# State sums and their blends: interleaved with other stages, or three groups in a row

### Which function is being tuned?

```python
ctx = causal_ema(x, tau_ctx)
wg = sigmoid(einsum('btc,ec->bte', concat([x, ctx]), Wg) + bg)
gated = x * wg
h1 = gelu(einsum('btc,hc->bth', x, Wn1) + bn1)
mod = 0.5 + sigmoid(einsum('bth,dh->btd', h1, Wn2) + bn2)
traces = vmap(lambda tau, m: causal_ema(gated * m[..., None], tau))(tau_raws, moveaxis(mod, -1, 0))
temporal = einsum('dbtc,dc->btc', traces, softmax(blend, axis=0))
gate = sigmoid(einsum('btc,ec->bte', temporal, Wtemp) + btemp)
soma = gelu(einsum('btc,ec->bte', x, Wsoma) + bsoma)
out = einsum('btc,ec->bte', soma * gate, Wout)
x = x + layernorm(out) * gamma + beta
# second layer: per sequence, the weights of its language
h = relu(x @ W1[lang] + b1[lang]); x = x + layernorm(x + h @ W2[lang] + b2[lang]) * gamma[lang] + beta[lang]
```

### Which lines change?

In each half of a pass, the three state groups on TensorE follow each other with no other stage between them, and so do the three blend groups on VectorE. The order of the ring's uses is changed to fit. The stages that stood between them come before or after. In the second half of the pass, `tail_w2` of half 1 now stands before the state groups and `front_soma` of half 1 behind all three; on VectorE `second_norm` of half 1 stands behind the three blends.

```diff
 DVE_FILLS = fills("""
-    lag0:0-1 modT:0 lag0:2-8 lag1:0-1 state0:0-1 lag1:2 state0:2-3 lag1:3 state0:4-5 lag1:4-6
-    state1:0-3 lag1:7 state1:4-5 lag1:8 carryT:0-2
+    lag0:0-1 modT:0 lag0:2-8 lag1:0-1 state0:0-5 lag1:2-6 state1:0-5 lag1:7-8 carryT:0-2
 """)
@@ TensorE, one_pass
                 heavy(lag_banks, 1, 0, 2)
                 front(front_mod)
                 front(front_gate, 0)
-                heavy(states, 0, 0)
+                for i in range(3):
+                    heavy(states, 0, i)
                 tail(tail_yT, 0)
-                heavy(lag_banks, 1, 2, 3)
-                heavy(states, 0, 1)
                 tail(tail_yT, 1)
-                heavy(lag_banks, 1, 3, 4)
+                heavy(lag_banks, 1, 2, 4)
                 front(front_gate, 1)
-                heavy(states, 0, 2)
                 tail(tail_w1)
                 heavy(lag_banks, 1, 4, 7)
                 front(front_soma, 0)
                 tail(tail_w2, 0)
                 heavy(carried, 0)
-                heavy(states, 1, 0)
                 tail(tail_w2, 1)
+                for i in range(3):
+                    heavy(states, 1, i)
                 front(front_soma, 1)
-                heavy(states, 1, 1)
-                heavy(lag_banks, 1, 7, 8)
-                heavy(states, 1, 2)
-                heavy(lag_banks, 1, 8, 9)
+                heavy(lag_banks, 1, 7, 9)
                 heavy(carried, 1)
@@ VectorE, one_pass
                 front(gate_scan, 0)
-                heavy(blended_states, 0, 0)
-                heavy(lag_products, 1, 2, 3)
-                heavy(blended_states, 0, 1)
+                for i in range(3):
+                    heavy(blended_states, 0, i)
                 front(gated_x, 0)
-                heavy(lag_products, 1, 3, 4)
+                heavy(lag_products, 1, 2, 4)
                 front(gate_scan, 1)
-                heavy(blended_states, 0, 2)
                 heavy(lag_products, 1, 4, 5)
                 front(gated_x, 1)
                 heavy(lag_products, 1, 5, 7)
                 tail(second_norm, 0)
-                heavy(blended_states, 1, 0)
+                for i in range(3):
+                    heavy(blended_states, 1, i)
                 tail(second_norm, 1)
-                heavy(blended_states, 1, 1)
                 tail(second_residual, 0)
-                heavy(lag_products, 1, 7, 8)
-                heavy(blended_states, 1, 2)
+                heavy(lag_products, 1, 7, 9)
                 tail(second_residual, 1)
-                heavy(lag_products, 1, 8, 9)
```

### What did one profiled run look like?

One profiled execution on the slowest core, in us unless ns is written; L12 is line 12 of the kernel. 1 busy time (PEld: TensorE's weight loads), 2 busy tenths in 40 slices (PEclk: granted clock), 3 DMA queues, 4 the chain that ended last, 5 costly groups with the idle time before them and its releaser, 6 DMA issues.

```text
span 888.7 us, 17604 instructions
## 1 busy us (share of the span) xinstructions
PE 804.1 (90%) x4809; PEld 594.1 (67%) x4809; DVE 650.0 (73%) x1425; ACT 329.6 (37%) x650; POOL 568.7 (64%) x639
## 2 busy tenths in 40 slices
PE   3699989999898998989899998999989899998973
PEld 1576767777576776767667685767758577776743
DVE  7775777877777785787778677776776778678744
ACT  4232443344244333424334351424324333341312
POOL 2384939577493956849386583956748395674823
PEclk9799999999999999999999999999999999999977
DMA  3204023131413313141331314223141321313231
GB/s 107 63 10 120 25 84 107 49 120 39 131 46 89 100 48 119 36 119 58 94 95 45 122 32 118 64 58 108 44 135 35 101 88 48 118 43 104 61 115 37
DMA packets 79017, 69.59 MB, mean 78 GB/s; under 512 B 40291, under 2 KB 66670, under 8 KB 78958
## 3 DMA queue, kind: packets, MB, share of 16 engines
q1 hardware_dynamic: 78814, 68.86, 26.5%
q10 hardware_dynamic: 144, 0.13, 0.1%
HBM read 60.57 MB, written 8.39 MB: 78 GB/s over the span
## 4 chain that ended last, share of the span: by engine, by line
PE 75%; DVE 15%; issue 7%; ACT 1%; DVEq 1%; DMA 0%; ACTq 0%
PE vbank L406 15%; PE xbank L406 10%; PE vbank L562 8%; PE abank L575 8%; PE xbank L513 7%; PE xbank L503 6%; PE vbank L435 5%; PE abank L534 4%; DVE blended L1077 4%; PE abank L406 3%; PE abank L522 2%; PE abank L463 2%; PE vbank L591 2%; PE xbank L546 2%; PE abank L492 2%
## 5 line engine op out<-in xcount | busy, mean ns | idle before, releaser
L867 POOL TENSOR_TENSOR temporal<-temporal,prod 128x480 f32<-128x480 f32 (+14 forms) x480 | 352.4, 734 | 217.9 <-DVE prod L973 180.2
L406 PE MATMUL vbank<-mods,lagw 128*128 128x512 f32 (+8 forms) x864 | 225.5, 377 | 15.3 <-ACT b1g L819 6.6
L406 PEld LDWEIGHTS vbank<-mods,lagw 128*128 128x128 f32 x864 | 141.9, 191 | 44.9 <-issue 27.9
L971 DVE TENSOR_TENSOR prod<-vbank,g 128x480 f32<-128x480 f32 (+7 forms) x256 | 136.7, 534 | 29.6 <-PE vbank L435 25.0
L1077 DVE TENSOR_TENSOR blended<-vbank,bw 128x512 f32<-128x512 f32 x192 | 122.8, 682 | 9.6 <-PE vbank L562 7.4
L562 PE MATMUL vbank<-grows,modrows 64*128 64x256 f32 x768 | 108.9, 402 | 3.9 <-DVE blended L1077 2.0
L406 PE MATMUL xbank<-xs,wg 128*128 128x512 f32 x384 | 100.4, 411 | 0.1
L562 PEld LDWEIGHTS vbank<-grows,modrows 64*128 64x128 f32 x768 | 66.1, 186 | 38.6 <-issue 23.0
L435 PE MATMUL vbank<-mod,lagw_far 128*128 128x32 f32 (+6 forms) x448 | 91.0, 285 | 0.0
L575 PE MATMUL abank<-blended,carrypow 128*32 128x256 f32 x768 | 68.3, 413 | 24.4 <-DVE blended L1077 24.4
L406 PEld LDWEIGHTS xbank<-xs,wg 128*128 128x128 f32 x384 | 71.3, 192 | 21.5 <-DVE y L1038 4.0
(11 more groups left out here) (118 smaller groups left out, 1177.5 us busy)
## 6 DMA issues: line engine op xcount, KB each, us to landing
rows<-in_rows SPq DMA_DIRECT2D x128, 192.0 KB, 3.4
w<-in_w SPq DMA_DIRECT2D x256, 64.0 KB, 2.7
xT<-in_xT SPq DMA_DIRECT2D x16, 512.0 KB, 3.7
xn<-in_x SPq DMA_DIRECT2D x16, 512.0 KB, 3.5
out_dram<-y SPq DMA_DIRECT2D x16, 512.0 KB, 3.1
blended<-in_wgT SPq DMA_DIRECT2D x1, 512.0 KB, 5.5
blended<-in_wsT SPq DMA_DIRECT2D x1, 256.0 KB, 5.3
wt<-in_wtT SPq DMA_DIRECT2D x1, 256.0 KB
```

The source lines that it names most:

```text
L406: last = pe.matmul(out, w(a), x(b), start=start and i == 0, stop=stop and i == 2)
L867: pool.tensor_tensor(to, to, frm, ALU.add).then_inc(lags_added, 1)
L971: last = dve.tensor_tensor(to[:, :, NK * j:T], bank[:, :, NK * j:T], g[s.par][:, e, :, 0:T - NK * j], ALU.mult)
```

### What were the times without the change?

| | |
|---|---|
| time, median of 3 runs | 882.79 us (882.76 to 883.22) |
| the profiled execution's own time | 890.74 us |
| its span | 888.7 us, mean granted clock 0.976 |
| TensorE matmul, busy | 804.1 us, 90% |
| VectorE, busy | 650.0 us, 73% |
| GpSimd, busy | 568.7 us, 64% |
| ScalarE, busy | 329.6 us, 37% |
| DMA moved | 69.59 MB, 78 GB/s |
| chain that ended last, by engine | PE 75%, DVE 15%, issue 7%, ACT 1%, DVEq 1% |

### What was predicted before the run?

TensorE was taken to bound most of the kernel, 90% busy. Loop edges, hidden longer stages and other passes summed to 5.0 - 6.5 + 1.5 = 0 us, giving 884 us, range 873 to 895.

### What happened to the run time?

New time over old: 1.0262, so slower.

| | before | after |
|---|---|---|
| median | 882.77 us (880.83 to 883.22, 4 runs) | 906.77 us (901.38 to 913.35, 4 runs) |
| span of the profiled execution | 888.7 us | 911.3 us |
| its mean granted clock | 0.976 | 0.958 |
| TensorE busy | 804.1 us | 807.1 us |
| chain: PE, DVE, issue, POOL | 75%, 15%, 7%, none | 67%, 17%, 10%, 3% |

The kernel became slower: ratio 1.0262, interval 1.0185 to 1.0339. Their granted clocks order them: 913.35 us at 0.958, 908.46 at 0.966, 905.08 at 0.969, 901.38 at 0.973.

A forecast was written before the change was run, and what follows sets the result against it.

The forecast's parts named there:

- the sum: Over the whole kernel: 5.0 us lost at loop edges, 6.5 gained in long-stage passes, 1.5 lost in others, 0 us together.
- the step that failed: In some five passes with carried sums of 3.58 us instead of 1.93, the longer stage is hidden, gaining about 1.3 us each.
- the addition start 1.7 us later: At the pass's end, VectorE adds the carried sums about 1.7 us later, behind GpSimd's additions; its gapless parts end 1.0 later.
- An edge pass was to cost 1.0 us: At some five loop edges, where VectorE sets the pace, the later end of the addition costs 1.0 us each.
- Another pass was to cost 0.3 us: In the other five passes, neither at loop edges nor with the longer carried sums, the change costs 0.3 us each.
- The ring of banks: First half: three groups need six banks of a four-bank ring, so the third group waits 0.7 us for the first's blends.
- The saving at the joints: On TensorE, where half-row matmul groups now adjoin: 0.2 us saved at each of four joints per pass, 0.8 us.
- The other side: TensorE runs ahead, keeping most passes' 1.5 us and the joints, less two ring waits: 0.7 us a pass, 872 us; faster 0.37.

### Why was the prediction wrong?

The forecast was 884 us with a range of 873 to 895; measured were 906.8. Most of the waits were foreseen; the sum was not.

In this part a pass is the time from one start of VectorE's addition of the carried sums to the next. It is an edge pass when the hardware loop jumps back at its start, and a plain pass otherwise. Fourteen passes of a trace are compared, and "a fall" is a drop of TensorE's granted clock from 2.4 to 1.2 GHz.

**Main cause.** The change puts VectorE's products of lags 7 and 8 behind three blends and a layer norm. GpSimd gets them together and late, and its 2.3 us of additions hold up VectorE's addition of the carried sums, which frees the banks that TensorE needs at the start of the next pass. TensorE waits there 20.9 us over the kernel, and at the five loop edges 9.9 us in place of 4.5. This is shown by moving those products, and what feeds and follows them on the other two engines, ahead of the norm with the rest of the change kept: 868.9 us instead of 907, and these waits fell to 3.2 and 4.2 us. The three moves were not tried one by one. Regrouping the first half of the pass alone gave 888.0 us against 883.9 (ratio 1.0023, interval 0.9995 to 1.005, not distinguishable from none), the second half alone 897.2 us (ratio 1.0144).

**Second cause, and the step that failed.** The forecast took some five passes, whose carried sums took 3.58 us instead of 1.93, as passes with a longer stage that the new order would hide, for a gain of 6.5 us. This is the step that failed. The stage was not longer: the granted clock was 0.65 in that stretch, after TensorE had waited 1.54 us. The trace holds four of them, not five, and it is of an execution that took 890.74 us, while the forecast started from the median of 882.8; of 20 later runs of the kernel before, 12 took 881.6 to 883.9 us at a mean clock of 0.985 to 0.988, against 0.976 in the traced one, so by their clock the usual runs had little of this to give back. After the change the clock fell in nine of fourteen passes instead of three. In place of a gain stands a loss. In the two profiled executions the falls took 14.9 us after and 5.1 us before (a pass with a fall less its length without one, summed), a net 9.8 us. Adding matmuls into TensorE's two waits at the start of a pass, 1.7 us long and at the edges 1.3 and 2.4 us, left no fall in the fourteen passes and brought 907.6 to 899.8 us with more work done. That ties the falls to these waits. Why the kernel before, with a wait of 1.54 us in nearly every pass, had only three falls stays open: without a fall TensorE idles 2.3 us of its plain and 3.9 us of its edge passes, after the change 3.0 and 6.3 us, but with the first half alone changed it was 2.8 and 4.7 us and one fall.

**The waits themselves, by terms.** The forecast had the addition start 1.7 us later and its parts end 1.0 us later. It started 14.62 us after the pass's first carried sums instead of 13.20, 1.4 us later, and ended 0.7 us later. An edge pass was to cost 1.0 us and cost 1.4 (54.7 against 53.3). There VectorE also idles between the addition and its next product: 2.5 to 2.7 us before, 2.8 to 3.2 us after, and 1.5 to 1.7 us with the products moved forward; what sets this length is not shown. Another pass was to cost 0.3 us and cost 0.55 (51.5 against 50.95). Over seven plain, five edge and the two outer passes that is 3.9 + 7.0 + 0.9 = 11.8 us. With the clock's 9.8 us it makes 21.6 of the 22.6 us between the two spans, 888.7 and 911.3 us.

**The ring of banks.** The forecast's sum had a wait of 0.7 us in the first half and none in the second; TensorE waits 0.57 us in the first and mostly 0.51 us in the second, 17.0 us in all. The saving at the joints of the row-half groups was put at 0.2 us each; two groups in a row took 2.00 us where two single ones take 2.12 us (twice 1.06 us from one to the next stage), 0.1 us. The Trainium skill, page "TensorEngine Tiling (Array Packing)", section "PSUM Bottleneck", states that tiling speeds up TensorE but not the emptying of PSUM. The trace agrees: VectorE takes 3.80 us for six blends against TensorE's 3.1 us for the matmuls of three groups, and the ring's waits lie between these groups.

**The other side.** The forecast also named the strongest way to a faster kernel: 872 us, with TensorE running ahead and only the ring's waits lost. The late addition ruled it out. Once the products were moved as well, the kernel took 868.9 us; a plain pass was 0.75 us shorter than before, where this way had 0.7 us a pass, and an edge pass 1.3 us shorter, which it had not.

### What carries over to other kernels?

When stages are put in a row, follow what the displaced ones feed: a product that moves behind a norm on one engine can hold up a third engine's additions, and the wait shows at the start of the next pass rather than where the change was made. Before costing a stage by an outlier row, look at the granted clock of that stretch, and at whether the traced execution is a usual one. Price a new idle stretch on TensorE not only by its own length but by the clock that may fall behind it.

### What did the runs show of the hardware?

- In a kernel whose TensorE is busy 89%, the clock fell from full speed during or shortly after waits of 1.2 to 2.4 us. Not every such wait brought a fall: the kernel before had one of about 1.54 us in nearly every pass and three falls in fourteen passes. A fall mostly made a pass 0.7 to 1.8 us longer, and 3.0 us in one where the clock stayed low about twice as long. Which passes had one changed from run to run, and the kernel after ran from 901 to 913 us, the slower runs at the lower mean clocks.
- At each of the five jumps back of the hardware loop VectorE idled between its last addition of a pass and the first product of the next: 2.5 to 2.7 us in the kernel before, 2.8 to 3.2 us after the change, 1.5 to 1.7 us with the products moved forward. At the ends of the other passes inside the loop it went on without a gap.
- Waits added up between the two halves of the change. Falls did not, in one traced execution of each: 1 and 4 with a half changed alone, 9 and 8 in two executions with both.
- Useless matmuls in a wait can pay: with 1.3 us of them in every pass and 1.7 us more at loop turns, the changed kernel was 7.8 us faster than without (899.8 against 907.6 us).
